# Attention's accumulator banks shared out anew: 1024-wide exponentials, 512-wide row maxima

## The edit

The first pass gets three single banks, used in a ring by 512-wide halves; each half gets its own maximum, and one more operation of VectorE joins the two sets of maxima at the end of a unit. The second pass gets two double banks, and each exponential reads and writes 1024 columns in place of 512. The transposes of `turns` now take two single banks of the ring, and the waits follow the new owners of the banks.

```diff
-        SB = [psum[:, 0:2, :], psum[:, 2:4, :]]
-        ST = [bank[4], bank[5], bank[6]]
+        SB = [bank[0], bank[1], bank[2]]
+        ST = [psum[:, 3:5, :], psum[:, 5:7, :]]
...
-        def slot_of(d, i):
+        def ring_of(i, hf):
-            return (d + i + (1 if i >= 2 else 0)) % 2
+            return (2 * i + hf + (2 if i >= 2 else 0)) % 3
...
-                if i < 2:
+                if i == 0:
                     if not fixed_below(u, 1):
-                        pe.wait_ge(sem("max_read"), 16 * u + (i - 1))
+                        pe.wait_ge(sem("max_read"), 32 * u)
                 elif i == 2:
-                    pe.wait_ge(sem("max_read"), 16 * u + 2)
-                elif i == 3:
                     if not fixed_below(u, 3):
                         pe.wait_ge(sem("out_read"), u - 2)
                     elif u > 0:
                         pe.wait_ge(sem("nmt_ready"), u)
-                    else:
-                        pe.wait_ge(sem("max_read"), 2)
+                    pe.wait_ge(sem("max_read"), 32 * u + 4)
+                elif i == 3:
+                    pe.wait_ge(sem("max_read"), 32 * u + 5)
                 else:
-                    pe.wait_ge(sem("max_read"), 16 * u + (i - 1))
+                    pe.wait_ge(sem("max_read"), 32 * u + (2 * i - 1))
...
# turns
-                if fixed_below(u, UNITS):
-                    pe.wait_ge(sem("max_read"), 16 * u + 1)
-                elif type(u) is not int:
-                    pe.wait_ge(sem("max_read"), 16 * u + 1)
+                if fixed_below(u, UNITS) or type(u) is not int:
+                    pe.wait_ge(sem("max_read"), 32 * u + 3)
...
# scores, the second pass
-                q = 4 * st + 2 * j
-                if q > 0:
-                    pe.wait_ge(sem("probs"), 4 * SPAN * kv + (q - 1))
-                elif not fixed_below(kv, 1):
-                    pe.wait_ge(sem("probs"), 4 * SPAN * kv)
+                if not fixed_below(g, 1):
+                    pe.wait_ge(sem("probs"), 2 * g + (j - 1))
...
# ScalarE
-                    for i in range(4):
-                        if i % 2 == 0:
-                            act.wait_ge(sem("score1"), 4 * g + (i + 2))
+                    for j in range(2):
+                        act.wait_ge(sem("score1"), 4 * g + 2 * (j + 1))
...
-                        act.activation(pp[:, 4 * (st % 2) + i, :], ST[(4 * st + i) % 3][:, :], ACT.Exp,
+                        i0 = 4 * (st % 2) + 2 * j
+                        act.activation(pp[:, i0:i0 + 2, :], ST[j], ACT.Exp,
...
# VectorE
-                        dve.tensor_reduce(m1[:, col:col + 1], SB[slot_of(d, i)].rearrange("p h n -> p (h n)"),
-                                          AX, ALU.max).then_inc(sem("max_read"), 1)
+                        for half in range(2):
+                            dve.tensor_reduce(m2[:, half, col:col + 1], SB[ring_of(i, half)][:, :],
+                                              AX, ALU.max).then_inc(sem("max_read"), 1)
...
+                    chain(dve.tensor_tensor(m1[:, :], m2[:, 0, :], m2[:, 1, :], ALU.max))
```

More of the change, by code:

```diff
@@ L234, in program @@
         pp = sb("pp", [P, 8, 512], where=tctx)
+        m2 = sb("m2", [P, 2, 2 * TB], where=tctx)
         m1 = sb("m1", [P, 2 * TB], where=tctx)
@@ L1550, in score @@
                         pe.wait_ge(sem("nmt_ready"), u)
-                    else:
-                        pe.wait_ge(sem("max_read"), 2)
-                else:
-                    pe.wait_ge(sem("max_read"), 16 * u + (i - 1))
-                S = SB[slot_of(d, i)]
+                    pe.wait_ge(sem("max_read"), 32 * u + 4)
+                elif i == 3:
+                    pe.wait_ge(sem("max_read"), 32 * u + 5)
+                else:
+                    pe.wait_ge(sem("max_read"), 32 * u + (2 * i - 1))
                 for hf in range(2):
                     r0 = HALF * hf
-                    pe.matmul(S[:, hf, :], qst[r0:r0 + KS, d % 4, j, t * P:(t + 1) * P],
+                    pe.matmul(SB[ring_of(i, hf)][:, :], qst[r0:r0 + KS, d % 4, j, t * P:(t + 1) * P],
                               kst[r0:r0 + KS, d // 2 % 2, hf * 512:(hf + 1) * 512], start=True, stop=True)\
@@ L1566, in turns @@
                     return
-                if fixed_below(u, UNITS):
-                    pe.wait_ge(sem("max_read"), 16 * u + 1)
-                elif type(u) is not int:
-                    pe.wait_ge(sem("max_read"), 16 * u + 1)
+                if fixed_below(u, UNITS) or type(u) is not int:
+                    pe.wait_ge(sem("max_read"), 32 * u + 3)
                 else:
-                    pe.wait_ge(sem("max_read"), 16 * UNITS)
+                    pe.wait_ge(sem("max_read"), 32 * UNITS)
                     pe.wait_ge(sem("out_read"), u - 3)
-                S = SB[d % 2]
+                N, O = SB[4 % 3], SB[5 % 3]
                 if exists(u - 1, UNITS):
@@ L1577, in turns @@
                     apart(pe, sem("apart_pe"))
-                    pe.transpose(S[:, 0, :].bitcast(F16)[0:2 * PAIR * TB, 0:P], nm[:, :, :].rearrange("p a c -> p (a c)"),
+                    pe.transpose(N[:, :].bitcast(F16)[0:2 * PAIR * TB, 0:P], nm[:, :, :].rearrange("p a c -> p (a c)"),
                                  identh[:, :]).then_inc(sem("nm_ps"), 1)
@@ L1582, in turns @@
                     for i in range(4):
-                        mm = pe.transpose(S[:, 1, i * P:(i + 1) * P], pvs[:, i * P:(i + 1) * P], ident[:, :])
+                        mm = pe.transpose(O[:, i * P:(i + 1) * P], pvs[:, i * P:(i + 1) * P], ident[:, :])
                     mm.then_inc(sem("out_turned"), 1)
@@ L1595, in values @@
                         pe.wait_ge(sem("pv_sb"), 4 * kv + d)
-                    pe.wait_ge(sem("probs"), 4 * g + 4)
+                    pe.wait_ge(sem("probs"), 2 * g + 2)
                 parts = PARTS if kt else 1
@@ L1613, in scores @@
                     return
-                q = 4 * st + 2 * j
                 if kt == 0 and j == 0:
                     pe.wait_ge(sem("rows_in"), ROW_COPIES * (4 * kv + d + 1))
-                if q > 0:
-                    pe.wait_ge(sem("probs"), 4 * SPAN * kv + (q - 1))
-                elif not fixed_below(kv, 1):
-                    pe.wait_ge(sem("probs"), 4 * SPAN * kv)
+                if not fixed_below(g, 1):
+                    pe.wait_ge(sem("probs"), 2 * g + (j - 1))
                 for hf in range(2):
                     r0 = HALF * hf
-                    pe.matmul(ST[(q + hf) % 3][:, :], kst[r0:r0 + KS + 2, d // 2 % 2, kt * P:(kt + 1) * P],
+                    pe.matmul(ST[j][:, hf, :], kst[r0:r0 + KS + 2, d // 2 % 2, kt * P:(kt + 1) * P],
                               qst[r0:r0 + KS + 2, d % 4, j, hf * 512:(hf + 1) * 512], start=True, stop=True)\
@@ L1644, in step @@
                 if exists(g, SPAN * KV):
-                    for i in range(4):
-                        if i % 2 == 0:
-                            act.wait_ge(sem("score1"), 4 * g + (i + 2))
-                        if i == 0 and not fixed_below(g, 2):
+                    for j in range(2):
+                        act.wait_ge(sem("score1"), 4 * g + 2 * (j + 1))
+                        if j == 0 and not fixed_below(g, 2):
                             act.wait_ge(sem("pv_step"), g - 1)
-                        act.activation(pp[:, 4 * (st % 2) + i, :], ST[(4 * st + i) % 3][:, :], ACT.Exp,
+                        i0 = 4 * (st % 2) + 2 * j
+                        act.activation(pp[:, i0:i0 + 2, :], ST[j], ACT.Exp,
                                        scale=1.0 / float(np.sqrt(HD))).then_inc(sem("probs"), 1)
@@ L1666, in step @@
                             act.wait_ge(sem("rows_in"), ROW_COPIES * (u - 1))
-                        act.activation(nmt[:, :], S[:, 0, :].bitcast(F16)[0:2 * PAIR * TB, 0:P], ACT.Copy)\
+                        act.activation(nmt[:, :], N[:, :].bitcast(F16)[0:2 * PAIR * TB, 0:P], ACT.Copy)\
                            .then_inc(sem("nmt_ready"), 1)
@@ L1672, in step @@
                             act.wait_ge(sem("out_added"), u - 3)
-                        act.activation(osb[:, :], S[:, 1, :], ACT.Copy).then_inc(sem("out_read"), 1)
+                        act.activation(osb[:, :], O[:, :], ACT.Copy).then_inc(sem("out_read"), 1)
             walk(None, act, 0, step)
@@ L1687, in step @@
                         dve.wait_ge(sem("score2"), 2 * (16 * u + (i + 1)))
-                        dve.tensor_reduce(m1[:, col:col + 1], SB[slot_of(d, i)].rearrange("p h n -> p (h n)"),
-                                          AX, ALU.max).then_inc(sem("max_read"), 1)
+                        for half in range(2):
+                            dve.tensor_reduce(m2[:, half, col:col + 1], SB[ring_of(i, half)][:, :],
+                                              AX, ALU.max).then_inc(sem("max_read"), 1)
                 if pos == TB - 1 and exists(u, UNITS):
-                    dve.wait_ge(sem("max_read"), 16 * (u + 1))
```

(4 more changed lines are left out.)

## The computation

```python
scores = jnp.einsum('bqhd,bkhd->bhqk', q, k) / jnp.sqrt(jnp.float32(D))
probs = jax.nn.softmax(scores.astype(jnp.float32), axis=-1)
out = jnp.einsum('bhqk,bkhd->bqhd', probs, v).reshape(B, S, E)
```

## The kernel as it stood

| what | value |
| --- | --- |
| time, median of 3 (lowest, highest) | 3565.56 us (3559.52 to 3566.01) |
| the profiled execution's own time | 3561.04 us |
| its span | 3559.2 us |
| TensorE busy / weight loads | 3263.6 us (92%) / 2194.6 us (62%) |
| VectorE busy | 2171.5 us (61%) |
| ScalarE busy | 1479.9 us (42%) |
| GpSimd busy | 998.4 us (28%) |
| 3100 to 3200 us of the span, inside the attention: TensorE, VectorE, ScalarE busy | 89.68, 90.05, 87.04 us of 100 |
| granted TensorE clock in that stretch | 1.00 |

### One profiled run, no edit

The page is one execution under the profiler, slowest core; times in us unless marked ns, Lnnn a source line. Parts: engine busy times, 40 slices in busy tenths (PEclk is TensorE's granted clock), DMA queues, the critical chain, the costliest instruction groups (busy, mean ns, idle before and its releaser), DMA issues.

```text
span 3559.2 us, 70122 instructions
## 1 busy us (share of the span) xinstructions
PE 3263.6 (92%) x23470; PEld 2194.6 (62%) x23470; DVE 2171.5 (61%) x3458; ACT 1479.9 (42%) x2628; POOL 998.4 (28%) x933
## 2 busy tenths in 40 slices
PE   6799999999999999999999999959776988889976
PEld 5577777777777777777777777747554222222224
DVE  4555555555555555555555555554767988888856
ACT  2223323332223322333232332223432888888874
POOL 2243333333333333333333333322432000000004
PEclk9899999999999999999999999979987999999998
DMA  1200000000000000000000000020001011111101
GB/s 72 79 17 16 29 19 16 18 31 16 18 28 19 16 29 19 16 20 29 16 18 28 19 16 29 16 83 1 1 0 23 19 25 24 25 24 23 23 1 48
DMA packets 42618, 86.34 MB, mean 24 GB/s; under 512 B 12432, under 2 KB 17232, under 8 KB 38064
## 3 DMA queue, kind: packets, MB, share of 16 engines
q1 hardware_dynamic: 41968, 83.32, 7.5%
q10 hardware_dynamic: 576, 2.10, 0.2%
HBM read 60.99 MB, written 8.39 MB: 19 GB/s over the span
## 4 chain that ended last, share of the span: by engine, by line
PE 78%; DVE 8%; issue 5%; ACT 3%; SPq 2%; POOL 2%; DMA 1%; DVEq 1%; ACTq 0%; POOLq 0%
PE psum L657 19%; PE psum L642 19%; PE psum L718 10%; PE psum L412 5%; DVE m L1688 4%; PE psum L1603 4%; PE psum L704 3%; PE psum L738 3%; PE psum L699 3%; PE psum L1623 3%; PE psum L740 3%; PE psum L688 2%; PE psum L1558 1%; SPq L1784 1%; ACT pp L1650 1%
## 5 line engine op out<-in xcount | busy, mean ns | idle before, releaser
L1688 DVE TENSOR_REDUCE m<-psum 128x1 f32<-128x1024 f32 x512 | 595.4, 1215 | 71.2 <-PE psum L1558 65.6
L806 ACT ACTIVATE kvt<-psum,w_down 128x512 f32<-128x512 f32 x256 | 176.0, 688 | 1000.4 <-PE psum L657 1000.4
L1650 ACT ACTIVATE pp<-psum 128x512 f32<-128x512 f32 x1024 | 556.3, 596 | 73.1 <-PE psum L1623 50.3
L934 DVE SCALAR_TENSOR_TENSOR y<-gate,at 128x512 f32<-128x512 f32 x128 | 142.9, 1116 | 520.1 <-ACT at L824 520.1
L923 DVE TENSOR_TENSOR x<-psum,x 128x512 f32<-128x512 f32 x512 | 346.0, 689 | 178.1 <-PE psum L718 170.8
L1603 PE MATMUL psum<-pp,vst 128*32 128x256 f32 (+1 forms) x3840 | 325.3, 411 | 15.5 <-ACT xb L1658 14.1
L969 POOL TENSOR_TENSOR w_lo<-w_raw,w_hi 128x512 f16<-128x512 f32 x131 | 152.8, 1177 | 648.9 <-ACT w_hi L774 638.5
L657 PE MATMUL psum<-w_lo,xa_hi 128*128 128x256 f16 x2048 | 309.9, 274 | 0.0
L657 PE MATMUL psum<-w_hi,xa_hi 128*128 128x256 f16 x2048 | 307.3, 273 | 0.0
L657 PE MATMUL psum<-w_hi,xa_lo 128*128 128x256 f16 x2048 | 307.2, 273 | 0.0
L977 POOL TENSOR_SCALAR w_raw<-w_raw,w_up 128x512 f32<-128x512 f32 x132 | 211.7, 1622 | 279.8 <-DVE w_up L854 279.8
(11 more groups left out here) (251 smaller groups left out, 5755.3 us busy)
## 6 DMA issues: line engine op xcount, KB each, us to landing
w_raw<-in_w_heads SPq DMA_DIRECT2D x33, 1024.0 KB, 4.7
ow_raw<-in_ow_heads SPq DMA_DIRECT2D x32, 256.0 KB, 2.5
qst<-qkt_hi SPq DMA_DIRECT2D x256, 32.0 KB, 2.0
x<-in_x SPq DMA_DIRECT2D x4, 1024.0 KB, 14.1
dt_tab<-in_decay SPq DMA_DIRECT2D x32, 128.0 KB, 2.0
x_kept<-x SPq DMA_DIRECT2D x1, 4096.0 KB, 16.0
x_in<-x_kept SPq DMA_DIRECT2D x4, 1024.0 KB, 9.0
qst<-qkt_lo SPq DMA_DIRECT2D x128, 32.0 KB, 2.0
```

What stands on the lines that cost most here:

```text
L806: act.activation(kvt[:, r, 2 * half:2 * half + 2, :, :], PKV[half].rearrange("p (c a n) -> p c a n", c=2, a=2), ACT.Silu, scale=w_down[:, ...
L1650: act.activation(pp[:, 4 * (st % 2) + i, :], ST[(4 * st + i) % 3][:, :], ACT.Exp, scale=1.0 / float(np.sqrt(HD))).then_inc(sem("probs"), 1)
L1688: dve.tensor_reduce(m1[:, col:col + 1], SB[slot_of(d, i)].rearrange("p h n -> p (h n)"), AX, ALU.max).then_inc(sem("max_read"), 1)
```

## Expected

VectorE was taken to bound the attention. Tile 2.2, turn 1.3 and join 0.2 us make 3.7 us a unit, 3.4 after hiding; 32 x 3.4 is 109 us, less some 3 at the tail: 3672 us, range 3635 to 3715.

## Measured

New time over old: 1.0172, so slower.

| kernel | median | lowest to highest | ratio to before, 95% interval |
| --- | --- | --- | --- |
| before | 3565.78 us | 3559.52 to 3566.09 | |
| changed | 3626.82 us | 3618.17 to 3627.41 | 1.0172 (1.0155 to 1.0190) |

The change makes the kernel 61 us slower. The profiled execution of the changed kernel took 3618.17 us with a span of 3616.4 us, 57.2 us more than the span of before.

What follows compares the result with a forecast made beforehand.

Steps and rivals of the forecast that it cites:

- The tile's term: In the three-bank loop of each tile: near 1.30 us against 1.16 us, 0.14 us times 16, about 2.2 us a unit.
- The turn's term: Where transposes wait for three half-reads and the next tile for the output copy: about 1.3 us more idle a unit.
- Joining the maxima: VectorE's added operation that joins the two sets of maxima, once a unit: an estimated 0.2 us.
- What hides: Part of the added time may hide in the 0.82 us stall once per unit: 3.4 us taken of the 3.7.
- The tail: At the end, where ScalarE alone is left, wider exponentials give back some 3 us.
- VectorE leads, ScalarE cannot pay: In the attention, VectorE's reductions (595.4 us busy) lead ScalarE's exponentials (535.2 us): added VectorE work costs time, ScalarE's savings gain none.

## Looking back

### Why the direction was right and the size wrong

The main cause of the 61 us is the turn of each of the 32 units, where the transposed maxima and outputs pass through the score tiles' banks. In the changed kernel the outputs' transposes sit in the same three banks as the score tiles, and the third tile's matmuls wait until ScalarE has copied them out: VectorE idles 1.8 us there, against 0.53 us before. From the second tile's start to the third's the mean grew by 1.09 us, 35 us over 32 units. With the output transposes and that wait left out, the kernel took 1.0083 times the time before in place of 1.0172, about 32 us less; as the transposes' own time went too, about 0.74 us a unit or 24 us of this is the wait. Put by itself on a kernel whose reductions were split and whose banks stayed as before, the same wait lengthened this interval by 0.72 us, 23 us in all, and the kernel by 35 us at a lower granted clock. It is not a loss that is got back by moving the transposes: with the turn in two parts and each half of a tile waited for by itself, the third tile followed without a gap, yet the kernel gained 18 us, of which only 8 in the steady units, as stalls came back in later places.

The second cause is the narrower maxima: with the reductions split and joined and nothing else changed, the kernel took 1.0039 times the time before, 14 us. The remaining 15 us were not isolated by a run; the traces place most of them at the opening of the attention and in the part of the turn that stays.

The forecast was 3672 us (3635 to 3715); 3626.8 us was measured, 8 us below the range. Point by point:

- **The tile's term failed.** It took the loop through the three banks as 0.68 + 0.15 + 0.45, near 1.30 us, against 1.16 us before, on all 16 tiles: 2.2 us a unit or 72 us. The loop measures 0.749 us from the start of a half's read to the start of the next tile's matmuls and 0.458 us from there to the next read, 1.207 us. The signalling is 0.07 us, 0.749 less the read's 0.684; the forecast's 0.15 us came with no row. The pace is VectorE's own anyway: with two double slots and no ring, the split reductions alone ran at 1.196 us a tile. Against 1.13 to 1.17 us at most places before, that is 0.03 to 0.07 us, and not on every tile: the third to fifth tiles already took 1.3 us. Summed over all places but the turn, the eviction of the outputs and the unit's end, the tiles gained 0.50 us a unit, 16 us where 72 were forecast. This alone is more than the whole miss.
- **The turn's term had the right wait, and its size came out by luck.** The forecast had 1.3 us more idle, from 1.5 us between the maxima's transpose and the copy's end, and 0.45 us of matmuls, less one half-read. But that sum is all the idle time after the change; less the 0.53 us before, it gives 0.8 us more. The whole idle time measures 1.78 to 1.81 us, 1.25 to 1.28 us more: 1.55 us to the copy's end, 0.15 us to the matmuls, 0.46 us to the read, less only 0.36 us that VectorE still read after the transpose had begun (3108.03 + 2.50 - 3110.17). The old stall was not taken off; against that, the cover was put at nearly twice its size and the step from the copy to the matmuls was left out. These errors cancel. From start to start the mean growth is 3.023 - 1.937 = 1.086 us, 35 us in all, as some turns were longer before.
- **Joining the maxima** was put at 0.2 us: 0.18 us and a gap, 3130.41 - 3130.20 = 0.21 us from its start to the next operation's.
- **What hides** in the stall at the eviction was put at 0.3 us; its interval shrank by 0.17 us in the mean. In the split kernel, where banks were as before, it shrank by 0.34 us.
- **The tail** was to give back 3 us: from the last reduction to the last exponential took 28.2 us before and 26.5 us after, 1.6 us less.
- **"VectorE leads, ScalarE cannot pay" held in its result.** With 512-wide exponentials put back into the changed kernel it took 1.0185 times the time before, against 1.0172, which the measurement hardly tells apart. The reading behind it was not exact, though. The 535.2 us set against VectorE's 595.4 us cover 985 of the 1024 exponentials; all are 556.3 us. And before, 14 exponentials ran without a gap in 8.04 us (the row below), 1.15 us a tile, so over such stretches ScalarE was as tight as VectorE. It is the change that gave it room: even with 512-wide exponentials put back it idles 128 us in front of them, against 72 us before. The Trainium skill, page "ScalarE: Activation LUTs", section "What ACT_TABLE_LOAD costs", has 0.833 ns per element and a fixed part on top; the rows agree, (1023 - 596) / 512 = 0.834 ns, so a wide exponential saves only the fixed part, 2 x 596 - 1023 = 169 ns by the recorded lengths.
- **The opening was not in the forecast.** The first two units, which have few or no exponentials beside them, took 51.4 us in place of 40.5 us, 10.9 us more. With the split reductions alone they took 44.2 us, and again 44.2 us with the three banks but the turn in two parts and each half waited for by itself; so about 7 us of it belong to the waits as the changed kernel has them.

The row of the exponentials before:

```profile
3130.53 8.04 ACT L1650 ACTIVATE pp<-psum 128x512 f32<-128x512 f32 x14 [0.62 <-PE psum L1623]
```

The windows of both kernels show what went on at the opening. Behind the window and its length stand the busy us of TensorE, its weight loads, VectorE, ScalarE and GpSimd, each with its number of instructions, then the granted clock, the DMA share and GB/s. Before:

```profile
2762.00:2772.00 10.00, 9.71 (x80) 2.00 (x78) 8.49 (x10) 7.90 (x15) 0.00 (x0) 0.81 0.00 0
2772.00:2782.00 10.00, 8.85 (x95) 2.25 (x93) 9.47 (x9) 8.49 (x18) 0.00 (x0) 1.00 0.03 6
```

Changed:

```profile
2762.00:2772.00 10.00, 6.36 (x28) 0.99 (x28) 9.03 (x15) 3.07 (x3) 0.00 (x0) 0.50 0.00 1
2772.00:2782.00 10.00, 9.61 (x60) 1.59 (x52) 6.25 (x10) 5.00 (x5) 0.00 (x0) 0.50 0.00 0
```

The exponentials begin 7.5 us later, and the clock stays at its lower level until past 2782 us where before it had risen by 2772 us. VectorE is busy 6.25 of 10 us there: for once it waits for a slow TensorE. How much of the 10.9 us is the clock and how much the longer stalls was not separated.

The account closes for the profiled executions: 28 units of 1.56 us are 43.6 us, the first two 10.9 us, the last two 4.1 us, less 1.4 us for the tail and the rest, 57.2 us of span.

### What to carry to other kernels

Before a ring of buffers is shortened, list every other tenant of its slots. Here the cost lay less in the narrower tiles than in the transposes that borrow two of three banks, which put a round through two other engines in front of the next tile. And a slower operation on the tightest engine does not cost its excess times its count: where that engine already waits, once a unit here, the excess fills the wait. When a new wait falls where the engine already idles, the old idle time has to be taken off the new before it is put in a sum.

### What the runs showed of the hardware

- A reduction of 512 elements from PSUM has a recorded length of 684 ns and one of 1024 has 1215 ns, but back to back they start 0.60 and 1.14 us apart. Consecutive reductions overlap by about 75 to 85 ns, so splitting one in two costs about 0.055 us and not the 0.153 us that the recorded lengths give.
- Added waits cost more than their length. With the reductions split and the banks as before, a wait of the third tile for the output copy lengthened the interval by 0.72 us a unit, 23 us, and the kernel by 35 us, at a granted clock of 0.95 in place of 0.99. With later transposes as well, the interval grew by 1.37 us, 44 us, and the kernel by 83 us, at 0.90.
- The changed kernel has stalls of VectorE nearly as long and kept 0.99 in its profiled execution. The traces differ in how TensorE waits: with both waits added it pauses 1.65 us in one piece in front of the transposes (median), and 13 of the 18 stretches at the lower level follow such a pause; in the changed kernel, where the ring holds its matmuls back earlier, no pause at the turn is over 0.55 us. No run varied this by itself. The changed kernel's other three executions, 8 to 9 us longer, had 0.962 to 0.963 over the whole run in place of 0.966, so they too lost some of the higher clock.
